# Moving the operands of VectorE's token-mixing products from SBUF to PSUM

## The chip, the core and the metric

The kernel runs on one core of a Trainium2 chip. The metric is the device time of one execution in microseconds (us). Three runs of the kernel before took 1240.09, 1239.67 and 1238.09 us; the median is 1239.67 us. This kernel's runs lie within 0.2% of each other.

## What is computed

A token-mixing convolution kernel (an S4D state-space kernel), then softmax attention over its own output, then a mixture of eight experts of which two are chosen for each row. Only the first of the three is touched by the change. Cut to that part:

```python
H, N, LLEN = 256, 64, 512                       # x is (32, 256, 64, 2): batch, channel, state, re/im
dt = exp(log_dt)                                # (H,)
w = -exp(log_w_real) + 1j * w_imag              # (H, N)
dtA = w * dt[:, None]
Cm = (x[..., 0] + 1j * x[..., 1]) * (exp(dtA) - 1.0) / w
h = 2 * einsum('chn,hnl->chl', Cm, exp(dtA[:, :, None] * arange(512))).real
# then: h = h + attention(layernorm(h)); h = h + experts(layernorm(h))
```

The output is (32, 256, 512) in float32.

## The kernel before

The kernel has three stages, each a block of five engine programs with a barrier between blocks: `build_tables` (powers of the exponentials), `mix_tokens` (the sum over the states) and `tower` (attention and experts, batch by batch). The change lies in `mix_tokens`; `tower` and `build_tables` are left as they are.

A position l in 0..511 is split as l = 128 m + 16 a1 + a0, so that exp(dtA l) is a product of three tables: coarse (m = 1 to 3, `coarse_a` and `coarse_b`), high (eight values of a1, `hi_a` and `hi_b`) and low (sixteen values of a0, `lo_cos` and `lo_sin`). The 128 partitions hold real and imaginary parts of the 64 states. The 256 channels are worked off in 32 groups of 8; a group g has two tiles of 4 channels, q = 2g and 2g+1. For each group:

- `p` (128 partitions x 4 steps m x 8 channels x 32 batches) is c times the coarse table. Step m = 0 is c itself, copied by ScalarE (`copy_c`, L388). For the other three steps VectorE multiplies `coarse_a` by c (`p_start`, L414), GpSimd multiplies `coarse_b` by the exchanged c into `p_part` (L357), and VectorE adds the two (`p_end`, L431). Each is one instruction of 768 elements a partition.
- `q` (for each tile, 4 channels x 128 fine positions) is `hi_a` times `lo_cos`, by VectorE for both tiles (`q_start`, L422). `q_part` is `hi_b` times `lo_sin`, by GpSimd for the first tile (L364) and by VectorE for the second (L426). Each is one instruction of 512 elements a partition; the low table is read with a step of 256 elements.
- TensorE multiplies for each channel `q` by `p` and `q_part` by `p` into one PSUM bank per tile (L463). A float32 matmul shows as two records, so a tile is 16 records.
- ScalarE copies the bank into `h_t` in SBUF (`store`, L394); SyncE loads the c of a later group (`load_c`, L72), four DMAs.

All tables, `q`, `q_part`, `p` and `p_part` lie in SBUF. VectorE's order is written out by hand: `p_end(g)`, `q_start` for both tiles, `q_part` of the second tile, `p_start(g+1)`. GpSimd alternates `q_part(g)` and `p_part(g+1)`; the second waits for `p_end(g)`, since there is one `p_part` buffer. `q` and `q_part` have a buffer for each tile of a group, so `q_start` of tile q waits for TensorE to be done with tile q-2. Four PSUM banks take tiles in turn, and TensorE's tile q waits for the store of tile q-4. The first two groups and the last two are written out, the others are loops of two groups.

Of the kernel before, what the change touches and what calls it, by code (L numbers as in the profile page):

```python
# [14 lines left out]
F32 = mybir.dt.float32  # L15
# [4 lines left out]
ALU = mybir.AluOpType  # L20
ACT = mybir.ActivationFunctionType
AX_X = mybir.AxisListType.X

P = 128
FINE = 128
FINE_LO = 16
# [266 lines left out]
                             bias=T["quarter"][:, 0:1]).then_inc(waves_ready, 1)  # L293


def mix_tokens(nc, D, T, W, PS, sem, c_here):

    H = D["log_dt"].shape[0]  # L300
# [17 lines left out]
    def c_count(g, p):  # L318

        return (g - p) * 2 * DMA + 4 * DMA  # L320

    def fine(table, q):
        return T[table][:, :, bass.ds(q * HALF, HALF)].rearrange("p a h -> p h a")

    def low(table, q):
        return fine(table, q).unsqueeze(2).to_broadcast([P, HALF, A1, FINE_LO])

    def high(table, q):
        return fine(table, q).unsqueeze(3).to_broadcast([P, HALF, A1, FINE_LO])

    def coarse(table, g):
        return T[table][:, :, bass.ds(g * GROUP, GROUP)].unsqueeze(3).to_broadcast([P, M - 1, GROUP, B])

    def over_steps(c):
        return c.unsqueeze(1).to_broadcast([P, M - 1, GROUP, B])

    with nc.Block() as block:

        @block.sync
        def _(sp):  # L340

            with sp.Fori(1, GROUPS // 2) as i:
                for p in range(2):

                    for readers in (p_first, p_part_ready, c_copied):
                        sp.wait_ge(readers, 2 * i + p - 1)
                    load_c(sp, D, T, 2 * i + p, p, c_here)

        @block.gpsimd
        def _(pool):  # L350
            G = nc.gpsimd

            def p_part(g, p, first):
                pool.wait_ge(c_here[p], c_count(g, p))
                if not first:
                    pool.wait_ge(p_ready, g)
                G.tensor_tensor(W["p_part"][:], coarse("coarse_b", g), over_steps(T["c"][p][:, 1, :, :]), ALU.mult)\  # L357
                    .then_inc(p_part_ready, 1)

            def q_part(g, first):  # L360

                if not first:
# [4 lines left out]
            p_part(0, 0, True)  # L367
            q_part(0, True)
            p_part(1, 1, False)
            q_part(1, False)  # L370
            p_part(2, 0, False)
            with pool.Fori(1, GROUPS // 2 - 1) as i:
                for p in range(2):
                    q_part(2 * i + p, False)
                    p_part(2 * i + p + 1, 1 - p, False)
            q_part(GROUPS - 2, False)
            p_part(GROUPS - 1, 1, False)
            q_part(GROUPS - 1, False)

        @block.scalar  # L380
        def _(act):
            S = nc.scalar

            def copy_c(g, p, first):
                act.wait_ge(c_here[p], c_count(g, p))
                if not first:
                    act.wait_ge(products_ready, 2 * (g - 1))
                S.activation(W["p"][p][:, 0, :, :], T["c"][p][:, 0, :, :], ACT.Copy).then_inc(c_copied, 1)  # L388

            def store(g, p):  # L390
                for s in range(2):
                    q = 2 * g + s
# [6 lines left out]
            copy_c(1, 1, True)
            with act.Fori(0, GROUPS // 2 - 1) as i:  # L400
                for p in range(2):
                    store(2 * i + p, p)
                    copy_c(2 * i + p + 2, p, False)
            store(GROUPS - 2, 0)
            store(GROUPS - 1, 1)

        @block.vector
        def _(dve):
            V = nc.vector

            def p_start(g, p):

                dve.wait_ge(c_here[p], c_count(g, p))
# [3 lines left out]
            def group(g, p, first, last):  # L417
                def q_start(s):
                    q = 2 * g + s
                    if not first or p:  # L420
                        dve.wait_ge(products_ready, q - 1)
                    V.tensor_tensor(W["q"][s][:], high("hi_a", q), low("lo_cos", q), ALU.mult).then_inc(q_ready, 1)  # L422

                def q_part(s):
                    q = 2 * g + s
                    V.tensor_tensor(W["q_part"][s][:], high("hi_b", q), low("lo_sin", q), ALU.mult).then_inc(q_part_too, 1)  # L426

                def p_end():
                    dve.wait_ge(p_part_ready, g + 1)
                    dve.wait_ge(p_first, g + 1)  # L430
                    V.tensor_tensor(W["p"][p][:, 1:M, :, :], W["p"][p][:, 1:M, :, :], W["p_part"][:], ALU.add)\  # L431
                        .then_inc(p_ready, 1)

                p_end()
                q_start(0)
                q_start(1)
                q_part(1)
                if not last:
                    p_start(g + 1, 1 - p)

            p_start(0, 0)
            group(0, 0, True, False)
            group(1, 1, True, False)
            with dve.Fori(1, GROUPS // 2 - 1) as i:
                for p in range(2):
                    group(2 * i + p, p, False, False)
            group(GROUPS - 2, 0, False, False)
            group(GROUPS - 1, 1, False, True)

        @block.tensor  # L450
        def _(pe):
            def group(g, p, first):
                pe.wait_ge(c_copied, g + 1)
                pe.wait_ge(p_ready, g + 1)
                for s in range(2):
                    q = 2 * g + s
                    pe.wait_ge(q_ready, q + 1)
                    pe.wait_ge((q_part_ready, q_part_too)[s], g + 1)
                    if not first:
                        pe.wait_ge(products_stored, q - 3)  # L460
                    for h in range(HALF):
                        for term in ("q", "q_part"):
                            last = nc.tensor.matmul(PS[2 * p + s][:, h * P:(h + 1) * P],  # L463
                                                    W[term][s][:, h, :, :].rearrange("p a1 a0 -> p (a1 a0)"),
                                                    W["p"][p][:, :, s * HALF + h, :],
                                                    start=(term == "q"), stop=(term == "q_part"))
                    last.then_inc(products_ready, 1)

            group(0, 0, True)
            group(1, 1, True)  # L470
            with pe.Fori(1, GROUPS // 2) as i:
                for p in range(2):
                    group(2 * i + p, p, False)
# [580 lines left out]
def build(nc, D, out):  # L1054
# [7 lines left out]
    with ExitStack() as ctx:  # L1062
        def sem(name):
            return ctx.enter_context(nc.semaphore(name))
# [10 lines left out]
        PS = [ctx.enter_context(nc.psum_tensor(f"bank{i}", [P, 512], F32)) for i in range(8)]  # L1075

        with ExitStack() as token_stack:
            HI = FINE // FINE_LO
# [27 lines left out]
            with ExitStack() as work_stack:  # L1106
# [4 lines left out]
                mix_tokens(nc, D, T, W, PS, sem, c_here)  # L1111

        with ExitStack() as tower_stack:
            W = tiles(tower_stack, {
# [45 lines left out]
```

## Time and profile before

| | us |
|---|---|
| median of three runs | 1239.67 |
| the runs | 1240.09, 1239.67, 1238.09 |
| span of the profiled execution | 1238.06 |
| its `build_tables`, from the start to VectorE's first product of `mix_tokens` | 90.2 |
| its `mix_tokens`, from that product to the last matmul record | 235.1 |
| its `tower`, the rest | 912.7 |

The span is what the trace covers of one execution. The lowest of the three runs is 0.03 us above it, the median 1.6 us. In the trace, L12 is line 12 of the kernel before; PE is TensorE's matmuls, PEld its weight loads, DVE VectorE, ACT ScalarE, POOL GpSimd, SP SyncE. A busy share averaged over the whole span mixes three stages with different limits, so the rows below are taken from one stage at a time.

### The profile page before, as it was taken

To read this page: it belongs to the slowest core of one execution; us is meant where nothing else is said; L and a number is where in the kernel's file an instruction comes from. 1 tells how busy PE (TensorE), PEld (TensorE's weight loads), DVE (VectorE), ACT (ScalarE), POOL (GpSimd) and SP (SyncE) were. 2 spreads that over 40 slices of the span, in tenths; PEclk is the share of its full clock that TensorE was granted. 3 is DMA by queue.
4 is the path that set the end of the run, shared out by engine and by line. 5 is a ranking of instruction groups with operands and counts; after the bars stand their busy time and mean duration, and the time that the engine had idled before them with its cause. 6 is when DMAs were issued, how large, how long until landed. Compare 5 with 4: busy or idle time off the path is not lost.

```text
span 1238.1 us, 22742 instructions
## 1 busy us (share of the span) xinstructions
PE 1024.9 (83%) x6818; PEld 622.6 (50%) x6912; DVE 1042.0 (84%) x2359; ACT 716.0 (58%) x1159; POOL 466.8 (38%) x618
## 2 busy tenths in 40 slices
PE   0006665666579999999999999999999999999997
PEld 0006565655435555555555555555555555555553
DVE  8999999999557888788888888888888788888885
ACT  6302333323456776677767666776776677667753
POOL 1675556455542323333223333322233333222321
PEclk9998989889889999999999999999999999999999
DMA  1001111111370000110100001001000110100001
GB/s 30 0 0 35 40 37 34 34 40 37 43 94 27 35 34 34 54 39 34 42 34 34 34 34 59 34 34 42 34 34 34 40 53 34 42 34 34 34 17 43
DMA packets 34417, 45.19 MB, mean 37 GB/s; under 512 B 12640, under 2 KB 22240, under 8 KB 34400
## 3 DMA queue, kind: packets, MB, share of 16 engines
q1 hardware_dynamic: 24912, 41.84, 9.5%
q0 software_dynamic: 9488, 3.15, 2.3%
q8 instruction: 8, 0.13, 0.0%
q14 instruction: 9, 0.07, 0.0%
HBM read 15.09 MB, written 16.78 MB: 26 GB/s over the span
## 4 chain that ended last, share of the span: by engine, by line
PE 50%; ACT 7%; issue 7%; DVE 6%; POOL 3%; POOLq 0%; ACTq 0%; DVEq 0%
PE bank L64 11%; PE bank L729 9%; PE bank L675 5%; PE bank L750 5%; PE bank L677 4%; PE bank L676 4%; PE bank L641 4%; PE bank L643 3%; PE bank L642 3%; ACT yt L816 3%; ACT x_hi L839 2%; DVE stats L910 2%; ACT p_hi L821 2%; POOL scale L598 2%; PE bank L713 1%
## 5 line engine op out<-in xcount | busy, mean ns | idle before, releaser
L463 PE MATMUL bank<-p,q 128*128 128x128 f32 x512 | 116.9, 314 | 175.6 <-DVE q L422 144.4
L729 PE MATMUL bank<-up,yt 128*128 128x512 bf16 x961 | 232.9, 379 | 3.4
L596 POOL TENSOR_SCALAR scale<-moments 128x1 f32<-128x1 f32 x128 | 28.3, 221 | 522.4 <-DVE moments L913 519.5
L463 PEld LDWEIGHTS bank<-p,q 128*128 128x128 f32 x512 | 87.9, 215 | 187.8 <-issue 109.3
L394 ACT ACTIVATE h_t<-bank 128x512 f32 (+1 forms) x64 | 66.7, 1042 | 162.4 <-PE bank L463 162.4
L729 PEld LDWEIGHTS bank<-up,yt 128*128 128x128 f16 x1024 | 98.8, 98 | 99.9 <-DVE hidden L970 0.6
L970 DVE SCALAR_TENSOR_TENSOR hidden<-bank,gates,silu 128x128 bf16<-128x128 f32 x512 | 140.7, 343 | 1.6 <-ACT silu L826 1.5
L821 ACT ACTIVATE p_hi<-bank 128x512 f16<-128x512 f32 x128 | 76.1, 594 | 83.5 <-PE bank L64 79.4
L750 PE MATMUL bank<-down,hidden_t 128*128 128x512 bf16 x481 | 116.0, 382 | 3.4 <-DVE hidden_t L978 1.7
L463 PE MATMUL bank<-p,q_part 128*128 128x128 f32 x512 | 110.0, 300 | 0.0
L826 ACT ACTIVATE silu<-bank 128x512 f32<-128x512 f32 x128 | 76.3, 596 | 55.8 <-PE bank L729 55.4
L422 DVE TENSOR_TENSOR q<-hi_a,lo_cos 128x512 f32 (+1 forms) x64 | 104.5, 1669 | 0.4
L930 DVE TENSOR_TENSOR p_lo<-bank,p_hi 128x512 f16<-128x512 f32 x128 | 88.3, 690 | 18.1 <-ACT p_hi L821 17.0
L641 PE MATMUL bank<-x_hi 128*128 128x512 f16 x256 | 98.4, 384 | 2.2 <-ACT probs L811 1.2
L675 PE MATMUL bank<-p_hi,xt_hi 128*128 128x512 f16 x256 | 98.0, 383 | 2.6 <-ACT x_hi L839 0.5
L811 ACT ACTIVATE probs<-bank,neg_max 128x512 f32<-128x512 f32 x128 | 86.7, 679 | 19.9 <-DVE neg_max L917 19.9
L642 PE MATMUL bank<-x_lo,x_hi 128*128 128x512 f16 x256 | 97.8, 382 | 0.0
L643 PE MATMUL bank<-x_hi,x_lo 128*128 128x512 f16 x256 | 97.8, 382 | 0.0
L917 DVE TENSOR_REDUCE neg_max<-bank 128x1 f32<-128x512 f32 x128 | 87.8, 686 | 11.8 <-PE bank L643 10.4
L677 PE MATMUL bank<-p_hi,xt_lo 128*128 128x512 f16 x256 | 97.5, 381 | 0.0
L676 PE MATMUL bank<-p_lo,xt_hi 128*128 128x512 f16 x256 | 97.5, 381 | 0.0
L983 DVE TENSOR_TENSOR h_t<-bank,h_t 128x512 f32 (+1 forms) x64 | 43.9, 686 | 58.5 <-PE bank L677 58.5
(152 smaller groups left out, 2313.9 us busy)
## 6 DMA issues: line engine op xcount, KB each, us to landing
out<-h_t SPq DMA_DIRECT2D x64, 256.0 KB, 2.0
h<-h_t SPq DMA_DIRECT2D x31, 512.0 KB, 2.9
c<-in_c SPq DMA_DIRECT2D x128, 64.0 KB, 2.2
up<-in_w POOLq DMA_DIRECT2D x16, 128.0 KB, 4.3
down<-in_w POOLq DMA_DIRECT2D x1, 1024.0 KB, 10.6
h_t<-in_log_dt SPq DMA_DIRECT2D x1, 128.0 KB, 2.9
h_t<-in_w_imag SPq DMA_DIRECT2D x2, 64.0 KB, 2.5
h_t<-in_log_w_real SPq DMA_DIRECT2D x2, 64.0 KB, 2.4
```

The source lines that it names most:

```text
L64: return nc.tensor.matmul(out, in_, ident, is_transpose=True, start=start, stop=stop, skip_group_check=True)
L422: V.tensor_tensor(W["q"][s][:], high("hi_a", q), low("lo_cos", q), ALU.mult).then_inc(q_ready, 1)
L463: last = nc.tensor.matmul(PS[2 * p + s][:, h * P:(h + 1) * P], W[term][s][:, h, :, :].rearrange("p a1 a0 -> p (a1 a0)"), W["p"][p][:, :, s ...
L641: mm(bank, hi[:, rows], hi, start=(c == 0), stop=False)
L642: mm(bank, hi[:, rows], lo, start=False, stop=False)
L643: last = mm(bank, lo[:, rows], hi, start=False, stop=(c == HC - 1))
L675: mm(A[c][:], hi, W["p_hi"][:, j, :], start=(j == 0), stop=False)
L676: mm(A[c][:], hi, W["p_lo"][:, j, :], start=False, stop=False)
L677: last = mm(A[c][:], lo, W["p_hi"][:, j, :], start=False, stop=(j == LC - 1))
L729: last = mm(F[2 * half + w][:], W["yt"][:, c, 0, k, :], W["up"][:, k, half, w, :], start=(k == 0), stop=(k == LC - 1))
L750: last = mm(O_BANK[:], W["hidden_t"][:, c, e, :], W["down"][:, e, :], start=(e == 0), stop=(e == E - 1))
L970: last = V.scalar_tensor_tensor(out=W["hidden"][:, c, half * HALF + e, :], in0=F[2 * half + 1][:, e * P:(e + 1) * P], scalar=W["gates"][:, ...
```

## The change

In `mix_tokens` PSUM is no longer eight banks for outputs. Banks 0 to 2 hold a copy of `coarse_a` and a buffer `first_p` for the product that `p_start` makes. Banks 3 and 4 hold in turn the part of `hi_a` and `hi_b` that belongs to a span of 32 channels (four groups). Banks 5 to 7 take the tiles. ScalarE copies the tables into PSUM: `coarse_a` once, at the start, and the high tables once for each of the eight spans, a span ahead. VectorE's five instructions of a group then read one operand from PSUM and one from SBUF, and `p_start` writes PSUM in place of SBUF. GpSimd's two instructions still read SBUF tables. TensorE waits for the store of tile q-3 in place of q-4. All loops of this stage are written out.

```diff
-def mix_tokens(nc, D, T, W, PS, sem, c_here):
+def mix_tokens(nc, D, T, W, PSUM, sem, c_here):
...
+    HI_SPAN = 512 // (2 * A1)
+    SPAN_GROUPS = HI_SPAN // GROUP
...
+    coarse_p = PSUM[:, 0:(M - 1) * H].rearrange("p (m h) -> p m h", m=M - 1)
+    first_p = PSUM[:, (M - 1) * H:(M - 1) * H + FIRST].rearrange("p (m h b) -> p m h b", m=M - 1, h=GROUP)
+    hi_p = [PSUM[:, bank * 512:(bank + 1) * 512].rearrange("p (t a h) -> p t a h", t=2, a=A1) for bank in (3, 4)]
+    OUT = [PSUM[:, bank * 512:(bank + 1) * 512] for bank in (5, 6, 7)]
...
+            def copy_hi(span):
+                if span >= 2:
+                    act.wait_ge(q_part_too, (span - 1) * SPAN_GROUPS)
+                here = slice(span * HI_SPAN, (span + 1) * HI_SPAN)
+                S.activation(hi_p[span % 2][:, 0, :, :], T["hi_a"][:, :, here], ACT.Copy)
+                S.activation(hi_p[span % 2][:, 1, :, :], T["hi_b"][:, :, here], ACT.Copy).then_inc(hi_copied, 1)
...
+            S.activation(coarse_p, T["coarse_a"][:], ACT.Copy).then_inc(coarse_copied, 1)
+            copy_hi(0)
+            copy_c(0)
+            copy_c(1)
+            for g in range(GROUPS):
+                if g % SPAN_GROUPS == 0 and g // SPAN_GROUPS + 1 < SPANS:
+                    copy_hi(g // SPAN_GROUPS + 1)
+                store(g)
+                if g + 2 < GROUPS:
+                    copy_c(g + 2)
...
-                V.tensor_tensor(W["p"][p][:, 1:M, :, :], coarse("coarse_a", g), over_steps(T["c"][p][:, 0, :, :]), ALU.mult)\
+                V.tensor_tensor(first_p, over_b(coarse_p, g), over_steps(T["c"][g % 2][:, 0, :, :]), ALU.mult)\
...
-                    V.tensor_tensor(W["p"][p][:, 1:M, :, :], W["p"][p][:, 1:M, :, :], W["p_part"][:], ALU.add)\
+                V.tensor_tensor(W["p"][g % 2][:, 1:M, :, :], first_p, W["p_part"][:], ALU.add).then_inc(p_ready, 1)
...
-                    V.tensor_tensor(W["q"][s][:], high("hi_a", q), low("lo_cos", q), ALU.mult).then_inc(q_ready, 1)
+                V.tensor_tensor(W["q"][s][:], high_p(0, q), low("lo_cos", q), ALU.mult).then_inc(q_ready, 1)
...
-                    V.tensor_tensor(W["q_part"][s][:], high("hi_b", q), low("lo_sin", q), ALU.mult).then_inc(q_part_too, 1)
+                V.tensor_tensor(W["q_part"][1][:], high_p(1, 2 * g + 1), low("lo_sin", 2 * g + 1), ALU.mult)\
...
-                    if not first:
-                        pe.wait_ge(products_stored, q - 3)
+                    if q >= 3:
+                        pe.wait_ge(products_stored, q - 2)
```

On VectorE, one group of the loop before reads as follows (`bank` is PSUM, every other name a tensor in SBUF; ISA rows compute addresses for the loop):

```order
L431 TENSOR_TENSOR p<-p,p_part 128x768 [waits p_first,p_part_ready]
L421 ISA
L422 ISA [waits products_ready]
L422 TENSOR_TENSOR q<-hi_a,lo_cos 128x512
L422 ISA [waits products_ready]
L422 TENSOR_TENSOR q<-hi_a,lo_cos 128x512
L426 ISA
L426 TENSOR_TENSOR q_part<-hi_b,lo_sin 128x512
L413 ISA
L414 ISA [waits c_here1]
L414 TENSOR_TENSOR p<-coarse_a,c 128x768
```

And one group of the changed kernel on the same engine, the first of a span of 32 channels, with the first row of the next:

```order
L434 TENSOR_TENSOR p<-bank,p_part 128x768 [waits p_part_ready,p_first,products_ready,hi_copied]
L440 TENSOR_TENSOR q<-bank,lo_cos 128x512 [waits products_ready] x2
L443 TENSOR_TENSOR q_part<-bank,lo_sin 128x512
L426 TENSOR_TENSOR bank<-bank,c 128x768 [waits p_ready,c_here1]
L434 TENSOR_TENSOR p<-bank,p_part 128x768 [waits p_first,p_part_ready,products_ready]
```

The order is the same; one of the two inputs is `bank` everywhere, `p_start` also writes `bank`, the address rows are gone, and `p_end` waits on two more semaphores.

On ScalarE, at the start of the stage, two copies of c stood first, and then the loop with the stores:

```order
L388 ACTIVATE p<-c 128x256 [waits c_here0]
L388 ACTIVATE p<-c 128x256 [waits c_here1]
L400 UNCONDITIONAL_BRANCH
L400 ISA
L394 ISA [waits products_ready]
L394 ACTIVATE h_t<-bank 128x4x4x32
```

Now table copies stand ahead of them, and the next span's ahead of the first stores:

```order
L407 ACTIVATE bank<-coarse_a 128x768
L391 ACTIVATE bank<-hi_a 128x256
L392 ACTIVATE bank<-hi_b 128x256
L398 ACTIVATE p<-c 128x256 [waits c_here0]
L398 ACTIVATE p<-c 128x256 [waits c_here1]
L391 ACTIVATE bank<-hi_a 128x256
L392 ACTIVATE bank<-hi_b 128x256
L403 ACTIVATE h_t<-bank 128x4x4x32 [waits products_ready] x2
L398 ACTIVATE p<-c 128x256 [waits products_ready,c_here0]
```

The copy of `coarse_a` comes ahead of everything that VectorE does in this stage, and a pair of high copies comes ahead of two stores in one group of four.

## Rows read from the trace of the kernel before

**Rows 1.** Busy time by engine in stretches of the span; first line: the columns.

```profile
core 0: us, PE busy (x) PEld busy (x) DVE busy (x) ACT busy (x) POOL busy (x), PEclk, DMA share, GB/s
95.70:325.40 229.70, 149.75 (x1024) 137.39 (x1024) 223.75 (x157) 72.05 (x94) 124.64 (x62) 0.91 0.12 34
...
500.00:1238.00 738.00, 720.61 (x4807) 400.48 (x4884) 603.97 (x1735) 500.70 (x838) 226.15 (x412) 1.00 0.10 37
```

**Rows 2.** Timeline of VectorE, start of `mix_tokens`: start, duration, engine, line, out<-in.

```profile
90.24 2.28 DVE L414 TENSOR_TENSOR p<-coarse_a,c 128x768 f32<-128x768 f32 x1 [0.31 <-PEq L106]
92.62 1.93 DVE L431 TENSOR_TENSOR p<-p,p_part 128x768 f32<-128x768 f32 x1
```

**Rows 3.** Timeline of VectorE, one group.

```profile
115.46 0.96 DVE L431 TENSOR_TENSOR p<-p,p_part 128x768 f32<-128x768 f32 x1
116.34 3.32 DVE L422 TENSOR_TENSOR q<-hi_a,lo_cos 128x512 f32 x2
119.59 1.03 DVE L426 TENSOR_TENSOR q_part<-hi_b,lo_sin 128x512 f32 x1
120.54 2.14 DVE L414 TENSOR_TENSOR p<-coarse_a,c 128x768 f32<-128x768 f32 x1
```

**Rows 4.** Timeline of GpSimd in the same group.

```profile
116.67 2.07 POOL L357 TENSOR_TENSOR p_part<-coarse_b,c 128x768 f32<-128x768 f32 x1 [2.12 <-DVE p L431]
120.10 1.76 POOL L364 TENSOR_TENSOR q_part<-hi_b,lo_sin 128x512 f32 x1 [1.36 <-PE bank L463]
```

**Rows 5.** GpSimd's two lines over the span: duration in ns, minimum/median/maximum.

```profile
L357 POOL TENSOR_TENSOR p_part<-coarse_b,c x32: 1478/2122/2167, 90.2 to 313.0; 128x768 f32<-128x768 f32 x32
L364 POOL TENSOR_TENSOR q_part<-hi_b,lo_sin x32: 1362/2084/2977, 91.7 to 316.1; 128x512 f32 x28, 128x512 f32<-128x512 f32 x4
```

**Rows 6.** Timeline of VectorE: a short `p_start`, and the last group.

```profile
127.83 0.95 DVE L414 TENSOR_TENSOR p<-coarse_a,c 128x768 f32<-128x768 f32 x1
128.89 1.95 DVE L431 TENSOR_TENSOR p<-p,p_part 128x768 f32<-128x768 f32 x1
...
319.19 0.96 DVE L431 TENSOR_TENSOR p<-p,p_part 128x768 f32<-128x768 f32 x1
320.07 2.01 DVE L422 TENSOR_TENSOR q<-hi_a,lo_cos 128x512 f32<-128x512 f32 x2
321.99 1.07 DVE L426 TENSOR_TENSOR q_part<-hi_b,lo_sin 128x512 f32<-128x512 f32 x1
```

**Rows 7.** Timeline of `tower`: a GpSimd product and a VectorE sum with a bank.

```profile
602.33 1.15 POOL L609 TENSOR_TENSOR x_lo<-whole,x_hi 128x512 f16<-128x512 f32 x1
...
602.84 0.68 DVE L983 TENSOR_TENSOR h_t<-bank,h_t 128x512 f32 x1
```

**Rows 8.** Two lines of VectorE over the span, in ns as in Rows 5.

```profile
L930 DVE TENSOR_TENSOR p_lo<-bank,p_hi x128: 672/692/694, 343.4 to 1200.6; 128x512 f16<-128x512 f32 x128
...
L236 DVE TENSOR_TENSOR h_t<-h_t x1: 425/425/425, 56.0 to 56.0; 128x256 f32<-128x256 f32 x1
```

**Rows 9.** ScalarE: a long row of `build_tables`, then two lines over the span.

```profile
39.68 3.69 ACT L292 ACTIVATE h_t<-h_t,quarter 128x4096 f32<-128x4096 f32 x1
...
L388 ACT ACTIVATE p<-c x32: 400/418/433, 90.2 to 313.0; 128x256 f32<-128x256 f32 x32
...
L394 ACT ACTIVATE h_t<-bank x64: 1024/1039/1080, 99.7 to 325.4; 128x512 f32 x60, 128x512 f32<-128x512 f32 x4
```

**Rows 10.** Busy time in two stretches of `mix_tokens`, columns as in Rows 1.

```profile
111.40:118.20 6.80, 5.94 (x27) 5.36 (x26) 6.60 (x6) 1.79 (x2) 3.01 (x3) 0.50 0.12 33
118.20:125.00 6.80, 3.91 (x32) 3.54 (x32) 6.70 (x6) 2.79 (x5) 3.38 (x3) 1.00 0.13 31
```

**Rows 11.** Timeline of TensorE, first records of the last two tiles.

```profile
321.24 0.48 PE L463 MATMUL bank<-p,q 128*128 128x128 f32 x2 [1.92 <-DVE q L422]
...
323.30 0.48 PE L463 MATMUL bank<-p,q 128*128 128x128 f32 x2
```

**Rows 12.** DMA issues of c, from the page.

```profile
c<-in_c SPq DMA_DIRECT2D x128, 64.0 KB, 2.2
```

More of the change, by code:

```diff
@@ L316, in mix_tokens, with c_count, high_p, over_b @@
     products_stored = sem("products_stored")
[L318 to L323, printed above, removed]
+    def c_count(g):
+        return (g // 2 + 1) * 4 * DMA
     def low(table, q):
-        return fine(table, q).unsqueeze(2).to_broadcast([P, HALF, A1, FINE_LO])
+        some = T[table][:, :, q * HALF:(q + 1) * HALF].rearrange("p a h -> p h a")
+        return some.unsqueeze(2).to_broadcast([P, HALF, A1, FINE_LO])
     def high(table, q):
-        return fine(table, q).unsqueeze(3).to_broadcast([P, HALF, A1, FINE_LO])
-    def coarse(table, g):
-        return T[table][:, :, bass.ds(g * GROUP, GROUP)].unsqueeze(3).to_broadcast([P, M - 1, GROUP, B])
+        some = T[table][:, :, q * HALF:(q + 1) * HALF].rearrange("p a h -> p h a")
+        return some.unsqueeze(3).to_broadcast([P, HALF, A1, FINE_LO])
+    def high_p(t, q):
+        span, at = divmod(q * HALF, HI_SPAN)
+        some = hi_p[span % 2][:, t, :, at:at + HALF].rearrange("p a h -> p h a")
+        return some.unsqueeze(3).to_broadcast([P, HALF, A1, FINE_LO])
+    def over_b(table, g):
+        return table[:, :, g * GROUP:(g + 1) * GROUP].unsqueeze(3).to_broadcast([P, M - 1, GROUP, B])
     def over_steps(c):
@@ L340, in _ @@
         def _(sp):
[L342 to L347, printed above, removed]
+            for g in range(2, GROUPS):
+                for readers in (p_first, p_part_ready, c_copied):
+                    sp.wait_ge(readers, g - 1)
+                load_c(sp, D, T, g, g % 2, c_here)
         @block.gpsimd
@@ L351, in _, with p_part, q_part @@
             G = nc.gpsimd
-            def p_part(g, p, first):
-                pool.wait_ge(c_here[p], c_count(g, p))
-                if not first:
+            def p_part(g):
+                pool.wait_ge(c_here[g % 2], c_count(g))
+                if g > 0:
                     pool.wait_ge(p_ready, g)
-                G.tensor_tensor(W["p_part"][:], coarse("coarse_b", g), over_steps(T["c"][p][:, 1, :, :]), ALU.mult)\
+                G.tensor_tensor(W["p_part"][:], over_b(T["coarse_b"], g), over_steps(T["c"][g % 2][:, 1, :, :]), ALU.mult)\
                     .then_inc(p_part_ready, 1)
-            def q_part(g, first):
-                if not first:
+            def q_part(g):
+                if g > 0:
                     pool.wait_ge(products_ready, 2 * g - 1)
@@ L365, in q_part @@
                     .then_inc(q_part_ready, 1)
[L367 to L378, printed above, removed]
+            p_part(0)
+            for g in range(GROUPS):
+                q_part(g)
+                if g + 1 < GROUPS:
+                    p_part(g + 1)
         @block.scalar
@@ L382, in _ @@
             S = nc.scalar
-            def copy_c(g, p, first):
-                act.wait_ge(c_here[p], c_count(g, p))
-                if not first:
+            def copy_hi(span):
[4 more added lines that the diff above has]
+                S.activation(hi_p[span % 2][:, 1, :, :], T["hi_b"][:, :, here], ACT.Copy).then_inc(hi_copied, 1)
@@ L387, in copy_c, with store @@
+            def copy_c(g):
+                act.wait_ge(c_here[g % 2], c_count(g))
+                if g >= 2:
                     act.wait_ge(products_ready, 2 * (g - 1))
[L388 to L392, printed above, removed]
+                S.activation(W["p"][g % 2][:, 0, :, :], T["c"][g % 2][:, 0, :, :], ACT.Copy).then_inc(c_copied, 1)
+            def store(g):
+                for q in (2 * g, 2 * g + 1):
@@ L399, in _ @@
[L399 to L405, printed above, removed]
+            S.activation(coarse_p, T["coarse_a"][:], ACT.Copy).then_inc(coarse_copied, 1)
+            copy_hi(0)
+            copy_c(0)
+            copy_c(1)
+            for g in range(GROUPS):
+                if g % SPAN_GROUPS == 0 and g // SPAN_GROUPS + 1 < SPANS:
[3 more added lines that the diff above has]
+                    copy_c(g + 2)
@@ L409, in _ @@
             V = nc.vector
-            def p_start(g, p):
-                dve.wait_ge(c_here[p], c_count(g, p))
-                V.tensor_tensor(W["p"][p][:, 1:M, :, :], coarse("coarse_a", g), over_steps(T["c"][p][:, 0, :, :]), ALU.mult)\
-                    .then_inc(p_first, 1)
[L417 to L421, printed above, removed]
-                    V.tensor_tensor(W["q"][s][:], high("hi_a", q), low("lo_cos", q), ALU.mult).then_inc(q_ready, 1)
-                def q_part(s):
-                    q = 2 * g + s
-                    V.tensor_tensor(W["q_part"][s][:], high("hi_b", q), low("lo_sin", q), ALU.mult).then_inc(q_part_too, 1)
-                def p_end():
-                    dve.wait_ge(p_part_ready, g + 1)
-                    dve.wait_ge(p_first, g + 1)
-                    V.tensor_tensor(W["p"][p][:, 1:M, :, :], W["p"][p][:, 1:M, :, :], W["p_part"][:], ALU.add)\
[L432 to L448, printed above, removed]
+            def p_start(g):
+                dve.wait_ge(c_here[g % 2], c_count(g))
+                if g > 0:
+                    dve.wait_ge(p_ready, g)
+                V.tensor_tensor(first_p, over_b(coarse_p, g), over_steps(T["c"][g % 2][:, 0, :, :]), ALU.mult)\
+                    .then_inc(p_first, 1)
@@ new lines, in p_end, with q_start @@
+            def p_end(g):
+                if g >= 2:
+                    dve.wait_ge(products_ready, 2 * (g - 1))
+                dve.wait_ge(p_part_ready, g + 1)
+                dve.wait_ge(p_first, g + 1)
+                V.tensor_tensor(W["p"][g % 2][:, 1:M, :, :], first_p, W["p_part"][:], ALU.add).then_inc(p_ready, 1)
+            def q_start(g, s):
+                q = 2 * g + s
+                if q >= 2:
+                    dve.wait_ge(products_ready, q - 1)
+                V.tensor_tensor(W["q"][s][:], high_p(0, q), low("lo_cos", q), ALU.mult).then_inc(q_ready, 1)
@@ new lines, in q_part @@
+            def q_part(g):
+                V.tensor_tensor(W["q_part"][1][:], high_p(1, 2 * g + 1), low("lo_sin", 2 * g + 1), ALU.mult)\
+                    .then_inc(q_part_too, 1)
+            dve.wait_ge(coarse_copied, 1)
+            p_start(0)
+            for g in range(GROUPS):
+                if g % SPAN_GROUPS == 0:
+                    dve.wait_ge(hi_copied, g // SPAN_GROUPS + 1)
+                p_end(g)
+                q_start(g, 0)
+                q_start(g, 1)
+                q_part(g)
+                if g + 1 < GROUPS:
+                    p_start(g + 1)
@@ L450, in _ @@
         @block.tensor
         def _(pe):
-            def group(g, p, first):
+            for g in range(GROUPS):
                 pe.wait_ge(c_copied, g + 1)
@@ L458, in group @@
                     pe.wait_ge((q_part_ready, q_part_too)[s], g + 1)
-                    if not first:
-                        pe.wait_ge(products_stored, q - 3)
+                    if q >= 3:
+                        pe.wait_ge(products_stored, q - 2)
                     for h in range(HALF):
                         for term in ("q", "q_part"):
-                            last = nc.tensor.matmul(PS[2 * p + s][:, h * P:(h + 1) * P],
+                            last = nc.tensor.matmul(OUT[q % 3][:, h * P:(h + 1) * P],
                                                     W[term][s][:, h, :, :].rearrange("p a1 a0 -> p (a1 a0)"),
-                                                    W["p"][p][:, :, s * HALF + h, :],
+                                                    W["p"][g % 2][:, :, s * HALF + h, :],
                                                     start=(term == "q"), stop=(term == "q_part"))
                     last.then_inc(products_ready, 1)
[L469 to L473, printed above, removed]
 def tower(nc, D, T, W, PS, sem, out):
@@ L1074, in build @@
         })
-        PS = [ctx.enter_context(nc.psum_tensor(f"bank{i}", [P, 512], F32)) for i in range(8)]
+        PSUM = ctx.enter_context(nc.psum_tensor("bank", [P, 8 * 512], F32))[:]
+        PS = [PSUM[:, i * 512:(i + 1) * 512] for i in range(8)]
         with ExitStack() as token_stack:
@@ L1110, in build @@
                 W["p_part"] = work_stack.enter_context(nc.sbuf_tensor("p_part", [P, M - 1, GROUP, B], F32))
-                mix_tokens(nc, D, T, W, PS, sem, c_here)
+                mix_tokens(nc, D, T, W, PSUM, sem, c_here)
         with ExitStack() as tower_stack:
```

10 lines of the change are left out of this document (7 added, 3 removed).

## Prediction, made before the changed kernel ran

> **What bounds the kernel now.** I read the busy time by stage first, because the change lies in one stage. From 95.7 to 325.4 us VectorE is busy for 223.75 of 229.70 us, TensorE's matmuls for 149.75, GpSimd for 124.64, ScalarE for 72.05 [rows 1]. So VectorE has no free time in this stage and all others do. A busy engine need not be a working one, so I next read VectorE's timeline. The first `p_end` starts at 92.62, the last at 319.19 [rows 2, 6]: 226.57 us for 31 steps from group to group, 7.31 us each. In one group [rows 3] the same kinds of instruction come in two lengths. `p_end`, 768 elements, takes 0.96; `p_start`, 768 elements too, takes 2.14. Two `q_start` take 3.32 together, where the last group, beside which GpSimd has nothing left to do, has the two in 2.01 [rows 6]. The reader should lay GpSimd's rows beside them: `p_part` is recorded from 116.67 to 118.74, `q_part` from 120.10 to 121.86 [rows 4], beside the two long VectorE rows. GpSimd suffers as well: `p_part` has a minimum of 1.48 and a median of 2.12 us, `q_part` 1.36 and 2.08 [rows 5]. Two engines that read only SBUF stretch each other, and the rows that are long are those of VectorE that a GpSimd row overlaps.
>
> **What the change removes.** The pace without that is added up from rows that no GpSimd row stretches, as distances from start to start: `p_start` to `p_end` 127.83 to 128.89 = 1.06; `p_end` to the first `q_start` 115.46 to 116.34 = 0.88; two `q_start` to `q_part` 320.07 to 321.99 = 1.92; `q_part` to `p_start` 119.59 to 120.54 = 0.95 [rows 3, 6]. Sum 4.81 us a group, against 7.31: 2.50 us, and 31 x 2.50 = 77.5 us.
>
> Does reading one operand from PSUM part the two engines? `tower` has the case: a GpSimd product with two SBUF inputs runs from 602.33 to 603.48, and in the midst of it VectorE adds a bank to an SBUF tensor from 602.84 in 0.68 us [rows 7]. Line L930, a bank and an SBUF tensor, has 672, 692 and 694 ns as minimum, median and maximum over 128 instructions [rows 8], in a stage where GpSimd is busy for 226.15 of 738 us [rows 1]. I take the hold as gone. The Trainium skill says the same of the reason (SBUF — State Buffer, "Who interferes with whom"): VectorE contends with GpSimd's reads only with two SBUF inputs; the trace agrees, at 0.68 us.
>
> Is an operand in PSUM dearer by itself? SBUF alone gives 0.425 us for 256 elements and 0.96 for 768 [rows 3, 8], so 0.69 for 512 on a straight line; L930 has 0.69 with a bank as input. So nothing is added for a PSUM input. Here the Trainium skill speaks against the change (VectorE: DVE Perf Modes, "The TRN2 errata"): its table has 120 cycles of fixed cost from PSUM and 58 from SBUF, 62 more at 0.96 GHz. By that, an estimate from that page, 160 instructions of 65 ns would give back 10 us; the 0.69 us above does not show it.
>
> Two costs have no row. **A PSUM output of VectorE** (`p_start`): the nearest row says nothing added (0.96). From below I allow 0.06 us less; from above, the costliest access that the trace shows: `q_part` at 1.03 us is 0.34 above the line for 512 elements, 0.66 ns an element; on 768 elements that is 0.51 us more, 32 x 0.51 = 16 us. I take zero, nearest to L930. **`q_start` and `q_part` with a bank and one stepped SBUF input**: I take 1.03 as now, because the stepped low table stays in SBUF, and GpSimd shows a like surplus: 1.36 us for 512 stepped elements against 1.48 for 768 [rows 5]. From below it is 0.69, L930.
>
> **What it adds.** ScalarE copies `coarse_a` ahead of the first `p_start`. From 0.418 us for 256 elements to 3.69 for 4096 [rows 9] it is 0.85 ns an element, so 0.85 us for 768. `p_start(0)` then starts at about 91.15 instead of 90.24, but takes 0.96 instead of 2.28 [rows 2], and `p_end(0)` starts at 92.2 instead of 92.62: a gain of 0.4. The first high copies, 2 x 0.42, end at 91.95, under `p_start(0)`. The seven other pairs stand in ScalarE's queue ahead of two stores, in one group of four; ScalarE's group is 2 x 1.04 + 0.42 = 2.5 us, 3.3 with them, of 4.81 [rows 9], and their wait is on a `q_part` of the group before, so they cost nothing while that slack stands. If it did not, 7 x 0.84 = 6 us.
>
> **Three banks for four.** TensorE's tile takes 2.06 us at the full clock (321.24 to 323.30 [rows 11]). The store of tile q-3 has two tiles' time, over 4 us, for its 1.04; no wait. The next limits are TensorE at 2 x 2.06 = 4.1 us a group, then the ring through the second tile's buffers: `q_start` 0.96, `q_part` 1.03, tile 2.06 and two hand-overs of 0.1 make 4.25. Both lie below 4.81. GpSimd's shortest rows sum to 2.84 us, its hand-overs included about 3.1. The four loads of c have nearly two groups, 8.7 us, from `p_start(g)` to `p_start(g+2)`; each lands 2.2 us after its issue [rows 12]. The loops written out remove address rows that lie under VectorE's running instructions: zero. `p_end`'s further waits are met long before: zero.
>
> **TensorE's clock.** At 0.50 of the clock 27 records take 5.94 us, at 1.00 32 take 3.91 [rows 10]: 3.5 us a tile of 16 against 2.0. At half clock TensorE needs 7.0 us a group and would be the bound. It is slow at the start of the stage now, beneath VectorE's 7.31; then one or two tiles would show, which I put at 2 us. Afterwards it would be busy some 80% of the time instead of 65% (149.75 of 229.70), and `tower`, at 98%, keeps 1.00 from 500 us on [rows 1].
>
> **Sum.** 77.5 + 0.4 - 2 = 76 us off the span of 1238.06, which gives 1162. The median of the runs is 1.6 us above this span, so 1239.67 - 76 = 1163.7, say 1164 us.
>
> **The rivals.**
> A. *`q` gets cheaper too.* If the surplus of the stepped table comes from two SBUF inputs together, `q` falls to 0.69, VectorE to 3.8 us a group, and TensorE bounds at 4.1 to 4.25: 0.6 to 0.7 x 31 = 17 to 22 us more, 1142 to 1147. Against it: GpSimd's like surplus. 13%.
> B. *PSUM is dearer, or the half clock returns.* A PSUM output at the price of a stepped access gives 1164 + 16 = 1180. The half clock for 10 us in every 55, as in this stage now, would cost about 3 us in each of three groups or four: 1173 to 1176. The skill's 62 cycles belong here. 17%.
> C. *The change does not part the engines.* Something other than the two SBUF inputs holds VectorE, half or all of the 2.50 stays: 1200 to 1240. Against it stands [rows 7]. 4%.
> D. *Slower.* PSUM is now used by three engines at once. If VectorE waited for TensorE's tile or ScalarE's store at the neighbouring banks as it now waits for GpSimd, two holds of a tile, 4.1 us a group, would replace 2.50: 1240 + 32 x 1.6 = 1291. It decides from 2.5 us of holds a group on. Against it: L930 never exceeds 694 ns while TensorE is busy for 98% of `tower` and ScalarE reads banks. 3%.
>
> **How the numbers follow.** My forecast, VectorE at 4.7 to 5.0 us a group (1158 to 1170), has 63%. The range reaches to A below and over B above: 1141 to 1180, with C and D left out. A difference of 0.2%, 2.5 us, is about what a measurement of this kernel can tell. Faster by more takes the forecast, A, B and most of C: 96%; within 0.2%, 1%; slower, 3%.
>
> **What would show it.** After the change `p_start` and `p_end` should both read about 0.96 us with little spread, `q` 1.03, GpSimd's rows 1.4 to 1.5; the step from `p_end` to `p_end` 4.8. TensorE's granted clock should be 1.00 from the third group on. A `q` row of 0.7 says A; a `p_start` above 1.0 or clock rows of 0.50 say B; long VectorE rows beside GpSimd rows say C; long ones beside tiles or stores say D. The forecast is wrong if VectorE is idle for more than a few us in the stage: then another engine has become the bound.

## The result, and the profile after

The changed kernel takes 1163.16 us (median of four runs, 1161.93 to 1163.37), the kernel before 1239.76 in the same comparison. The ratio is 0.9383, with a 95% interval from 0.9369 to 0.9396. The forecast was 1164, the range 1141 to 1180. The profiled execution's span is 1160.1 us, 78.0 less than 1238.06.

The stage first. This is the busy time in a stretch of `mix_tokens` of the changed kernel (columns as in [rows 1]: PE, PEld, DVE, ACT, POOL, granted clock, DMA share, GB/s):

```profile
100.00:240.00 140.00, 111.32 (x932) 106.48 (x932) 136.13 (x146) 72.42 (x101) 84.26 (x59) 1.00 0.19 54
```

VectorE is still the engine without free time, 136.13 of 140 us. TensorE went from 65% busy in [rows 1] to 80%, at a granted clock of 1.00 in this stretch, where it was 0.91.

Then VectorE's timeline of the changed kernel, one group, which answers to [rows 3]:

```profile
112.59 0.96 DVE L434 TENSOR_TENSOR p<-bank,p_part 128x768 f32<-128x768 f32 x1
113.47 1.97 DVE L440 TENSOR_TENSOR q<-bank,lo_cos 128x512 f32<-128x512 f32 x2
115.36 1.02 DVE L443 TENSOR_TENSOR q_part<-bank,lo_sin 128x512 f32<-128x512 f32 x1
116.32 0.95 DVE L426 TENSOR_TENSOR bank<-bank,c 128x768 f32<-128x768 f32 x1
117.40 0.96 DVE L434 TENSOR_TENSOR p<-bank,p_part 128x768 f32<-128x768 f32 x1
```

And GpSimd's timeline there, which answers to [rows 4]:

```profile
111.99 1.39 POOL L374 TENSOR_TENSOR q_part<-hi_b,lo_sin 128x512 f32<-128x512 f32 x1 [1.61 <-PE bank L471]
113.70 1.49 POOL L368 TENSOR_TENSOR p_part<-coarse_b,c 128x768 f32<-128x768 f32 x1 [0.31 <-DVE p L434]
```

The two engines run over each other as before (113.70 to 115.19 lies over the two `q_start`), but no row is long: 1.97 for the pair where it was 3.32, and 0.95 for `p_start` where it was 2.14. The spread over the whole stage says the same; here are the six lines in ns, minimum/median/maximum, the last two beside [rows 5]:

```profile
L426 DVE TENSOR_TENSOR bank<-bank,c x32: 946/962/978, 91.4 to 241.1; 128x768 f32<-128x768 f32 x32
L434 DVE TENSOR_TENSOR p<-bank,p_part x32: 956/958/959, 92.5 to 242.2; 128x768 f32<-128x768 f32 x32
L440 DVE TENSOR_TENSOR q<-bank,lo_cos x64: 999/1017/1305, 93.4 to 244.0; 128x512 f32<-128x512 f32 x64
L443 DVE TENSOR_TENSOR q_part<-bank,lo_sin x32: 1023/1034/1050, 95.3 to 245.0; 128x512 f32<-128x512 f32 x32
L368 POOL TENSOR_TENSOR p_part<-coarse_b,c x32: 1482/1484/1487, 90.6 to 238.5; 128x768 f32<-128x768 f32 x32
L374 POOL TENSOR_TENSOR q_part<-hi_b,lo_sin x32: 1370/1383/1471, 92.0 to 241.6; 128x512 f32<-128x512 f32 x32
```

GpSimd's medians fell from 2122 and 2084 ns to 1484 and 1383, close to the minima before (1478 and 1362): the hold, an engine's wait inside an instruction that counts as busy, went both ways, and both ends of it are gone.

Where do the 78 us come from? The start and the end of the stage on VectorE, to lay beside [rows 2] and [rows 6]:

```profile
91.44 0.96 DVE L426 TENSOR_TENSOR bank<-bank,c 128x768 f32<-128x768 f32 x1 [1.13 <-ACT bank L407]
92.54 0.96 DVE L434 TENSOR_TENSOR p<-bank,p_part 128x768 f32<-128x768 f32 x1
...
97.27 0.96 DVE L434 TENSOR_TENSOR p<-bank,p_part 128x768 f32<-128x768 f32 x1
98.17 1.30 DVE L440 TENSOR_TENSOR q<-bank,lo_cos 128x512 f32<-128x512 f32 x1
99.96 1.06 DVE L440 TENSOR_TENSOR q<-bank,lo_cos 128x512 f32<-128x512 f32 x1 [0.48 <-PE bank L471]
...
102.98 0.96 DVE L434 TENSOR_TENSOR p<-bank,p_part 128x768 f32<-128x768 f32 x1
...
242.23 0.96 DVE L434 TENSOR_TENSOR p<-bank,p_part 128x768 f32<-128x768 f32 x1
```

From the first `p_end` to the last it is 149.69 us, against 226.57: 76.9 us of the 78.0. One of the 31 steps is long, the second group's, 97.27 to 102.98: there VectorE waits for TensorE's first tiles. Two rows of TensorE from there:

```profile
96.09 0.63 PE L471 MATMUL bank<-p,q_part 128*128 128x128 f32 x2
...
98.19 0.39 PE L471 MATMUL bank<-p,q_part 128*128 128x128 f32 x2
```

The first tile's pairs of records start 0.43 us apart, the spacing of the stretch at 0.50 in [rows 10], and from 97.75 on 0.22 apart; I call this the half clock, though the clock column reads 1.00 there too. The 29 steps after it take 4.80 us each. The remaining 1.1 us lie behind the last `p_end` (917.9 us against 918.9) and ahead of the first (0.1). Three quarters of the former lie in `tower`, which was not changed, and are less than runs of one kernel differ by.

### The profile page after: what moved, and what is told of

The parts are those of the page before. It is cut to its first block, busy times and chain, and to the rows that moved or that the text cites. A ratio compares the mean times of both kernels' runs of the same rounds, so it can differ in the third digit from the quotient of the medians.

```text
span 1160.1 us, 21857 instructions
## 1 busy us (share of the span) xinstructions
PE 997.8 (86%) x6818; PEld 603.0 (52%) x6912; DVE 962.5 (83%) x2359; ACT 723.0 (62%) x1176; POOL 429.8 (37%) x618
## 4 chain that ended last, share of the span: by engine, by line
PE 54%; ACT 8%; issue 7%; DVE 6%; POOL 3%; POOLq 0%; ACTq 0%; DVEq 0%
PE bank L64 12%; PE bank L731 10%; PE bank L752 5%; PE bank L677 5%; PE bank L679 5%; PE bank L678 5%; PE bank L643 4%; PE bank L645 4%; PE bank L644 4%; ACT yt L818 3%; ACT x_hi L841 2%; DVE stats L912 2%; ACT p_hi L823 2%; POOL scale L600 2%; PE bank L715 1%
## 5 line engine op out<-in xcount | busy, mean ns | idle before, releaser
L471 PE MATMUL bank<-p,q 128*128 128x128 f32 x512 | 102.7, 283 | 124.3 <-DVE q L440 94.7
L471 PEld LDWEIGHTS bank<-p,q 128*128 128x128 f32 x512 | 78.3, 193 | 129.4 <-issue 129.3
L403 ACT ACTIVATE h_t<-bank 128x512 f32<-128x512 f32 x64 | 67.9, 1061 | 78.2 <-PE bank L471 78.2
L471 PE MATMUL bank<-p,q_part 128*128 128x128 f32 x512 | 99.7, 277 | 0.0
L841 ACT ACTIVATE whole<-h_t,shift,scale 128x512 f32 (+1 forms) x64 | 52.1, 814 | 57.6 <-POOL shift L603 57.6
```

Of the source, the lines that this page charges most:

```text
L471: last = nc.tensor.matmul(OUT[q % 3][:, h * P:(h + 1) * P], W[term][s][:, h, :, :].rearrange("p a1 a0 -> p (a1 a0)"), W["p"][g % 2][:, :, ...
```

## The experiments

**Everything back in SBUF.** Loops written out and three banks stay; ScalarE's table copies go.

```diff
-                V.tensor_tensor(first_p, over_b(coarse_p, g), over_steps(T["c"][g % 2][:, 0, :, :]), ALU.mult)\
+                V.tensor_tensor(W["p"][g % 2][:, 1:M, :, :], over_b(T["coarse_a"], g), over_steps(T["c"][g % 2][:, 0, :, :]), ALU.mult)\
...
-                V.tensor_tensor(W["q"][s][:], high_p(0, q), low("lo_cos", q), ALU.mult).then_inc(q_ready, 1)
+                V.tensor_tensor(W["q"][s][:], high("hi_a", q), low("lo_cos", q), ALU.mult).then_inc(q_ready, 1)
...
```

> The changed kernel with all operands of VectorE's five instructions back in SBUF and no table copies; the written-out loops and the three output banks stay. Theory H (the hold): the 2.50 us a group come from VectorE and GpSimd holding each other when VectorE has two SBUF inputs, and loops and banks count for nothing: 1240 us within 3, 7.3 us a group, q_start pairs 3.3 us and half of p_start and p_end rows at 2.0 to 2.1, granted clock falling again to 0.50 in places. Rival L (loops and banks have a share): clearly below 1235 us.

Measured: 1240.45 us, 1.0012 of before (1.0002 to 1.0021). Three of its lines, in ns, and its busy time over the stage:

```profile
L368 POOL TENSOR_TENSOR p_part<-coarse_b,c x32: 1477/2164/2175, 90.5 to 314.2; 128x768 f32<-128x768 f32 x32
...
L422 DVE TENSOR_TENSOR p<-coarse_a,c x32: 940/2136/2262, 90.5 to 318.1; 128x768 f32<-128x768 f32 x32
...
L436 DVE TENSOR_TENSOR q<-hi_a,lo_cos x64: 1032/1053/2369, 94.7 to 322.3; 128x512 f32<-128x512 f32 x64
```

```profile
100.00:320.00 220.00, 134.38 (x974) 124.81 (x974) 216.14 (x150) 70.04 (x91) 125.28 (x61) 0.94 0.13 35
```

All of the gain is gone, the long rows are back, and so are stretches of half clock (0.94 over the stage). Written-out loops and three banks count for nothing, to within 0.2%. The operands' place is the whole effect.

**Half of the change: only p in PSUM.** The high tables are read from SBUF.

```diff
-                V.tensor_tensor(W["q"][s][:], high_p(0, q), low("lo_cos", q), ALU.mult).then_inc(q_ready, 1)
+                V.tensor_tensor(W["q"][s][:], high("hi_a", q), low("lo_cos", q), ALU.mult).then_inc(q_ready, 1)
...
```

> Only p moves to PSUM (coarse_a and first_p); hi_a and hi_b are read from SBUF. Theory H: p_start and p_end read 0.96 throughout, the first q_start is still held by GpSimd's p_part, about 1.25 us a group comes back: 6.0 us a group, about 1164 + 31 x 1.2 = 1201 us (1195 to 1210). Rival L, that the gain comes from VectorE's PSUM accesses being quicker by themselves: no row long, 1164 to 1180.

Measured: 1201.69 us, 0.9705 of before (0.9688 to 0.9721). VectorE's timeline, GpSimd's beside it, and the stage:

```profile
147.81 0.96 DVE L431 TENSOR_TENSOR p<-bank,p_part 128x768 f32<-128x768 f32 x1
148.69 3.31 DVE L437 TENSOR_TENSOR q<-hi_a,lo_cos 128x512 f32<-128x512 f32 x2
...
153.97 0.96 DVE L431 TENSOR_TENSOR p<-bank,p_part 128x768 f32<-128x768 f32 x1
```

```profile
148.91 2.16 POOL L368 TENSOR_TENSOR p_part<-coarse_b,c 128x768 f32<-128x768 f32 x1 [0.86 <-DVE p L431]
```

```profile
100.00:280.00 180.00, 118.83 (x941) 109.31 (x941) 175.91 (x147) 67.47 (x89) 126.95 (x59) 1.00 0.16 43
```

The rows of p are at 0.96 and the pair of `q_start` is at 3.31, as before the change. The long rows all have two SBUF inputs, but not every such row is long: the first `q_start` of a group and VectorE's `q_part` (1.03 at the median) keep two as well and stay short, because they are running when GpSimd asks, and GpSimd's row is long in their place (2.16 for 1.48). The `q_start` that is held is the second, not the first as I had put it. The pace is 6.16 us a group (147.81 to 153.97), of the 6.0 expected. Over 31 steps that is 5 us more, so the agreement of the time with the expected 1201 is in part luck.

**The other half: only the high tables in PSUM.** `coarse_a` and the first product stay in SBUF.

```diff
-                V.tensor_tensor(W["p"][g % 2][:, 1:M, :, :], first_p, W["p_part"][:], ALU.add).then_inc(p_ready, 1)
+                V.tensor_tensor(W["p"][g % 2][:, 1:M, :, :], W["p"][g % 2][:, 1:M, :, :], W["p_part"][:], ALU.add).then_inc(p_ready, 1)
...
```

> Only the high tables move to PSUM; coarse_a and the first product of p stay in SBUF. Theory H: q_start and q_part read 1.03 throughout, p_start or p_end is still held by GpSimd's q_part, about 1.2 us a group comes back: 6.0 us a group, about 1201 us (1195 to 1210), so that the two halves of the change add up. Rival: both halves are needed, since a hold only moves from one instruction to the next: 1225 to 1240.

Measured: 1193.72 us, 0.9638 (0.9622 to 0.9654), 1.3 us below the expected stretch. VectorE and GpSimd, and VectorE's group of `q_start` with its idle time behind the second bar:

```profile
144.90 0.95 DVE L425 TENSOR_TENSOR p<-coarse_a,c 128x768 f32<-128x768 f32 x1
145.98 1.92 DVE L433 TENSOR_TENSOR p<-p,p_part 128x768 f32<-128x768 f32 x1
```

```profile
145.39 1.69 POOL L374 TENSOR_TENSOR q_part<-hi_b,lo_sin 128x512 f32<-128x512 f32 x1 [1.62 <-PE bank L469]
```

```profile
L439 DVE TENSOR_TENSOR q<-bank,lo_cos 128x512 f32<-128x512 f32 x64 | 66.8, 1070 | 7.0 <-PE bank L469 6.9
```

```profile
100.00:270.00 170.00, 126.32 (x942) 121.17 (x941) 159.70 (x145) 72.49 (x101) 91.72 (x59) 0.92 0.16 45
```

`p_start` was running when GpSimd asked, so it stayed short and GpSimd's row began with a wait (1.69 for 1.38); then `p_end` found GpSimd at work and took 1.92. A hold cost VectorE no more than what was left of GpSimd's instruction when VectorE asked (145.98 to 147.08), here 0.96 us and not the 1.2 that I had put. The halves save 37 and 45 us of 1238.74, together 82, where both at once save 77: they add up to within 5 us. In 7 of this run's 31 steps from `p_end` to `p_end` there is no hold at all (4.8 us), which is of that size; that these make the 5 us was not tested. This run also shows rival B's mechanism at work: the clock fell in this stage (0.92), and VectorE waited 6.9 us for tiles.

**GpSimd writes but does not read.** As the first experiment, with zeros written in place of GpSimd's products.

```diff
-                G.tensor_tensor(W["p_part"][:], over_b(T["coarse_b"], g), over_steps(T["c"][g % 2][:, 1, :, :]), ALU.mult)\
+                G.memset(W["p_part"][:], 0.0)\
...
-                G.tensor_tensor(W["q_part"][0][:], high("hi_b", 2 * g), low("lo_sin", 2 * g), ALU.mult)\
+                G.memset(W["q_part"][0][:], 0.0)\
...
```

> As e1_all_sbuf (everything in SBUF), but GpSimd's two products are replaced by writing zeros into p_part and q_part, so that it writes SBUF and reads none; the terms with coarse_b and with the first tile's hi_b are left out of the result. Theory H in the form that GpSimd's reads are what holds: VectorE's rows at 0.96 and 1.03, 4.8 us a group, 1162 to 1166 us with two SBUF inputs on VectorE. Rival: any GpSimd access to SBUF holds VectorE: rows long beside the GpSimd rows, 1190 us or more.

Measured: 1164.96 us, 0.9408 (0.9392 to 0.9423). VectorE, and GpSimd beside it:

```profile
146.39 0.96 DVE L422 TENSOR_TENSOR p<-coarse_a,c 128x768 f32<-128x768 f32 x1
147.48 0.96 DVE L430 TENSOR_TENSOR p<-p,p_part 128x768 f32<-128x768 f32 x1
148.35 2.03 DVE L436 TENSOR_TENSOR q<-hi_a,lo_cos 128x512 f32<-128x512 f32 x2
```

```profile
148.56 0.74 POOL L368 MEMSET p_part<- 128x768 f32 x1 [1.23 <-DVE p L430]
```

VectorE reads two SBUF tensors in every instruction, GpSimd writes SBUF in the midst of the `q_start` pair, and the pair takes 2.03. So it takes a read on GpSimd's side and a second SBUF input on VectorE's. The Trainium skill states just this pair of conditions (SBUF — State Buffer, "Who interferes with whom"), and these rows agree with it. The prediction shortened that rule: the same section of the Trainium skill excepts VectorE's two-port performance modes, and it says that `tensor_tensor` has none. Zeros are also quicker to write than a product to make (0.74 us for 1.48), but that is not what frees VectorE: a hold of 0.74 would show in the pair, and the pair takes what it took beside an idle GpSimd (2.01, [rows 6]). The pace is 4.89 us a group where the changed kernel has 4.80; the difference lies in the `q` rows (1.06 and 1.07 at the median for 1.02 and 1.03), so, by the pace, some 3 of the 77 us are due to something other than the hold.

**The low tables without a step.** Stored channel by channel, for both engines; `build_tables` writes them with the step instead.

```diff
-        some = T[table][:, :, q * HALF:(q + 1) * HALF].rearrange("p a h -> p h a")
+        some = T[table][:, q * HALF:(q + 1) * HALF, :]
         return some.unsqueeze(2).to_broadcast([P, HALF, A1, FINE_LO])
...
-            step(V.tensor_tensor(T["lo_sin"][:], T["frac"][:, 0:HI0, :], T["size"][:, 0:HI0, :], ALU.mult))
+            step(V.tensor_tensor(T["lo_sin"][:].rearrange("p h a -> p a h"), T["frac"][:, 0:HI0, :], T["size"][:, 0:HI0, :], ALU.mult))
...
```

> The changed kernel with the low tables stored channel by channel, so that VectorE and GpSimd read lo_cos and lo_sin without a step; the step goes into the writes of build_tables instead. Theory S (the surplus of q over the line of the unstepped rows belongs to the stepped SBUF read, wherever the other input lies): q_start and q_part at 0.69 us, GpSimd's q_part near 1.0, VectorE at 3.8 us a group, so that TensorE at 2 x 2.06 or the ring through its buffers bounds at 4.1 to 4.25: 18 to 23 us less in the stage; in build_tables lo_sin takes 4096 x 0.66 ns = 2.7 us more. Sum 1143 to 1148 us. Rival (the surplus comes from the repeated reading of the high table, in PSUM as in SBUF): q stays 1.03, 1163 to 1167 us.

Measured: 1137.61 us, 0.9179 (0.9167 to 0.9192), below the expected stretch. Three lines in ns, then VectorE's and TensorE's timelines:

```profile
L257 DVE TENSOR_TENSOR lo_sin<-h_t x1: 7053/7053/7053, 63.9 to 63.9; 128x4096 f32<-128x4096 f32 x1
...
L440 DVE TENSOR_TENSOR q<-bank,lo_cos x64: 681/681/692, 95.8 to 221.1; 128x512 f32<-128x512 f32 x64
...
L374 POOL TENSOR_TENSOR q_part<-hi_b,lo_sin x32: 1102/1108/1113, 94.4 to 219.3; 128x512 f32<-128x512 f32 x32
```

```profile
140.98 0.68 DVE L440 TENSOR_TENSOR q<-bank,lo_cos 128x512 f32<-128x512 f32 x1
141.96 0.69 DVE L440 TENSOR_TENSOR q<-bank,lo_cos 128x512 f32<-128x512 f32 x1 [0.30 <-PE bank L471]
```

```profile
141.88 0.46 PE L471 MATMUL bank<-p,q 128*128 128x128 f32 x2
...
143.73 0.39 PE L471 MATMUL bank<-p,q 128*128 128x128 f32 x2
...
146.03 0.46 PE L471 MATMUL bank<-p,q 128*128 128x128 f32 x2 [0.34 <-issue]
```

`q` falls from 1.02 to 0.68 and GpSimd's `q_part` from 1.38 to 1.11: the surplus is that of the stepped SBUF read. The step in VectorE's write of `lo_sin` costs 2.6 us, 7.05 for 4.42. What missed was TensorE's limit: a tile takes 1.85 us from start to start where it follows without a gap (141.88, 143.73), not the 2.06 that I had read from two tiles with a hand-over between [rows 11]. So two tiles take 3.70 us, no more than VectorE's own rows, which follow each other at 3.76 us a group where nothing is waited for. In every second group VectorE waits for a tile (0.30 us at 141.96) and the step is 4.15; the mean is 3.95 us a group, and not 4.1 to 4.25.

**Two output banks.**

```diff
-    OUT = [PSUM[:, bank * 512:(bank + 1) * 512] for bank in (5, 6, 7)]
+    OUT = [PSUM[:, bank * 512:(bank + 1) * 512] for bank in (5, 6)]
...
-                    if q >= 3:
-                        pe.wait_ge(products_stored, q - 2)
+                    if q >= 2:
+                        pe.wait_ge(products_stored, q - 1)
...
```

> The changed kernel with two output banks instead of three, so that tile q waits for the store of tile q-2. By the prediction's count the store of 1.05 us fits under the one tile between (2.0 us): nothing, 1162 to 1165 us. Rival (banks are the next limit, since ScalarE's queue holds copies between two stores): TensorE waits for ScalarE, up to 1 us a group shows on VectorE: 1170 to 1195 us.

Measured: 1162.80 us, 0.938 of before (0.9365 to 0.9394), the changed kernel's own 0.9383 to within the interval. VectorE's waits for TensorE over the stage, in all, times, longest:

```profile
DVE q L440 <- PE bank L471: 1.0, 2, 0.8
```

Not even the third bank is needed at this pace.

**The same remedy one stage earlier.** On top of the unstepped tables, `vr` and `vi` are copied to PSUM by ScalarE for VectorE's two products in `build_tables`.

```diff
+            act.wait_ge(v_known, 1)
+            S.activation(T["v_p"][:, 0, :], T["vr"], ACT.Copy)
+            S.activation(T["v_p"][:, 1, :], T["vi"], ACT.Copy).then_inc(v_copied, 1)
...
-            for to, v in (("hi_a", vr), ("hi_b", vi)):
-                step(V.tensor_tensor(T[to][:], co, v[:].unsqueeze(1).to_broadcast([P, CO0 - HI0, H]), ALU.mult))
+            dve.wait_ge(v_copied, 1)
+            for to, v in (("hi_a", 0), ("hi_b", 1)):
+                step(V.tensor_tensor(T[to][:], co, T["v_p"][:, v, :].unsqueeze(1).to_broadcast([P, CO0 - HI0, H]), ALU.mult))
...
```

> As e5_low_rows, and the same remedy in build_tables: ScalarE copies vr and vi (256 elements each) to PSUM, so that VectorE's two products hi_a and hi_b read one operand from PSUM while GpSimd multiplies from SBUF. Theory H: the two rows fall from 6.4 and 6.5 us to about 2.3, 8 us less on VectorE, of which GpSimd's two products before them (4.6 us each when not held) give back some, since the subtraction behind waits for them: the stage's start comes 4 to 9 us earlier, 1128 to 1134 us. Rival: GpSimd's chain is what bounds that place, VectorE only waits elsewhere: 1136 to 1139 us.

Measured: 1134.68 us, 0.9155 of before (0.9142 to 0.9167), between the two theories. VectorE's timeline at that place, and GpSimd's:

```profile
71.41 2.29 DVE L265 TENSOR_TENSOR hi_a<-h_t,bank 128x2048 f32<-128x2048 f32 x1
73.73 2.29 DVE L265 TENSOR_TENSOR hi_b<-h_t,bank 128x2048 f32<-128x2048 f32 x1
76.06 6.20 DVE L267 TENSOR_TENSOR hi_a<-hi_a,h_t 128x2048 f32<-128x2048 f32 x1
82.18 6.64 DVE L269 SCALAR_TENSOR_TENSOR hi_b<-hi_b,h_t 128x2048 f32<-128x2048 f32 x1
```

```profile
64.38 15.73 POOL L162 TENSOR_TENSOR h_t<-h_t 128x2048 f32<-128x2048 f32 x2 [13.74 <-DVEq L254]
80.07 6.61 POOL L154 TENSOR_TENSOR lo_cos<-h_t 128x2048 f32<-128x2048 f32 x1
```

The same place in the run of the unstepped tables, where these four instructions are two of L263 and one each of L265 and L267:

```profile
71.02 6.36 DVE L263 TENSOR_TENSOR hi_a<-h_t 128x2048 f32<-128x2048 f32 x1
...
83.91 6.53 DVE L265 TENSOR_TENSOR hi_a<-hi_a,h_t 128x2048 f32<-128x2048 f32 x1
90.36 2.28 DVE L267 SCALAR_TENSOR_TENSOR hi_b<-hi_b,h_t 128x2048 f32<-128x2048 f32 x1
```

The two products fall from 6.36 and 6.47 to 2.29 us as expected, 8 us. But the next two instructions still have two SBUF inputs. The first stays long beside GpSimd's rows (6.20 for 6.53), and the second, which came after them, now meets them: it takes 6.64 where it took 2.28. Some 3 us are left of 8. This is the fastest version of all that ran.

## Why the prediction was right, step by step

- **The bound.** VectorE, held by GpSimd: right. The first experiment gives the gain back in full, and the fourth takes the hold away by GpSimd's side alone. One reading was too wide: a GpSimd row over a VectorE row does not by itself make it long. In [rows 3, 4] VectorE's `q_part` is overlapped too (119.59 to 120.62, GpSimd from 120.10) and takes 1.03. It was running first, and then it is GpSimd that waits (1.76 for 1.36).
- **The pace, 4.81 us a group** from unstretched rows: 4.80 measured over 29 steps. The sum of start-to-start distances was the right one to make; a sum of durations would have counted each overlap of some 0.08 us.
- **No surcharge for a PSUM input**: right. `p_end` has 956 to 959 ns with a bank as input, and had 0.96 without. The Trainium skill's 62 cycles more from PSUM (VectorE: DVE Perf Modes, "The TRN2 errata") do not show here: by an estimate from these cycles they would have been 10 us, and 1174.
- **A PSUM output at no cost**: right, 962 ns at the median for `p_start`; of the 16 us that I left open above, nothing came.
- **`q` stays at 1.03**: right, 1.02 and 1.03, and for the reason given: the step belongs to the SBUF read, since without it `q` has 0.68.
- **The start**: ScalarE's `coarse_a` copy was put at 0.85 us and took 0.81. `p_start(0)` waited 1.13 us in all, and `p_end(0)` came 0.1 us earlier than before, of the 0.4 in the sum.
- **The half clock at the start** was the term that I sized worst within the sum: 2 us, and it was 0.9 (5.71 for the second step instead of 4.80).
- **Banks, ScalarE's queue, loads, loops**: all at zero, and all right. In the whole stage VectorE waits 1.1 us for the copy of `coarse_a` and 0.5 us for a tile, and for nothing else; two banks would do.
- **TensorE's limit** of 4.1 to 4.25 us, which mattered for rival A only, was too high: a group of unstepped rows took 3.95 on average. By the same sum rival A's time should have read about 1137, below the range that was meant to reach to it.
- **How close the number came is in part luck.** The sum was 76 us, and the span shrank by 78.0: 1.1 more for the half clock, 0.3 more for the pace and 1.0 behind the last `p_end`, which the sum did not have, less 0.3 at the start. So the span came out 2 us below the 1162 of the sum. The median came out within 1 us of 1164, because the profiled execution was the shortest of the four and the median lies 3.1 us above its span, where 1.6 was added.

## What to carry to other kernels

When two engines that read only SBUF are both busy and their rows come in a short and a long kind, lay their timelines over each other before blaming either: here a third of VectorE's time in a stage was waiting inside instructions that counted as busy. A copy of a small, often read table to PSUM by an engine with time to spare takes one operand out of SBUF, and it pays for each instruction that it covers, so cover all that meet the other engine, since a hold moves to the next pair that does. After that, read tables in the order in which they lie.

## What the runs showed of the hardware that I had not expected

- GpSimd's reads hold VectorE's instructions with two SBUF inputs; its writes of zeros, 0.74 us for 768 elements, do not. In the rows shown, the engine that asks second waits: VectorE 1.92 us for 0.96, GpSimd 1.76 for 1.36.
- A stepped float32 access costs a like amount in three of four cases: 0.66 ns an element for VectorE's read (1.02 to 0.68 us for 512), 0.54 for GpSimd's (1.38 to 1.11), 0.64 for VectorE's write (7.05 against 4.42 for 4096). GpSimd's stepped write is the exception, some 0.03: the first half of `lo_cos`, 2048 elements, took 4.74 us against 4.67.
- TensorE's granted clock does not follow its mean busy share: 1.00 over the stage at 66% with p alone in PSUM, 0.92 at 74% with the high tables alone, 1.00 at 80% with both. What in the order of its work decided that was not looked into.
